# Four conditioned layers on one core: where GpSimd builds the last layer's parameters

### What does this kernel compute?

```python
# layer 1 (the second), its end
y = merged @ merge_w.T + merge_b
h = rmsnorm(y, norm_out_w)                  # y * rsqrt(mean(y*y) + 1e-6) * norm_out_w
h = gelu(h @ ffn_w1.T + ffn_b1)
y = h @ ffn_w2.T + ffn_b2 + x
# layer 2 (attention), its start
xn = layer_norm(x) * (1 + scale_msa) + shift_msa
q, k, v = rope(xn @ Wq), rope(xn @ Wk), xn @ Wv
attn = softmax(q @ k.T * scale)
# layer 3 (the last), its parameters: they depend on no activation
dt = exp(log_step); Lam_bar = exp((Lam_re + 1j*Lam_im) * dt)
B_bar = ((Lam_bar - 1) / Lam)[:, None] * (B_re + 1j*B_im)
```

### What was edited?

Parts 2 to 4 of `s5p` on GpSimd move from one pass to the next: with `ahead` 1 they run for the last element (7) in pass 6, ahead of that element's `root4` and of `xb` of element 6; with `ahead` 0 they run in pass 7, behind both, and ahead of `xb` of element 7. Parts 0 and 1 stay, and `ones` stays behind part 4. The steps that follow `bb_ready` are put later to match: PE's turns behind the last `f1` of element 7, DVE's copies behind the first `x3` of element 7, and SP takes the first of its two `nkeep` items ahead of its wait for `s5_done`. No computation is added or taken away.

```diff
 POOL_TURN = (
-    ("rgg", 0, 1), ("s5p", 1, 1), ("s5p", 2, 1), ("s5p", 3, 1), ("s5p", 4, 1), ("sgn", 1, 3), ("hw", 0, 2), ("sgn", 2, 3), ("rms", 0, 4), ("sgn", 3, 3), ("mx", 0, 5),
+    ("rgg", 0, 1), ("s5p", 1, 1), ("s5p", 2, 0), ("s5p", 3, 0), ("s5p", 4, 0), ("sgn", 1, 3), ("hw", 0, 2), ("sgn", 2, 3), ("rms", 0, 4), ("sgn", 3, 3), ("mx", 0, 5),
...
     ("root4", 0, 1), ("x1", 0, 3), ("x1", 1, 3), ("setup", 0, 4), ("mx", 1, 5), ("x1", 2, 3), ("x1", 3, 3), ("x2", 1, 2), ("xb", 0, 0), ("mx", 2, 5),
...
 PE_TURN = (
...
-    ("xoq", 3, 1), ("y2", 1, 0), ("yo", 2, 1), ("hq", 4, 0), ("xq", 0, 2), ("yo", 3, 1), ("hq", 5, 0), ("f1", 7, -2), ("y2", 2, 0), ("proj", 0, 2),
-    ("hq", 6, 0), ("turn2", 0, -1), ("s5p", 0, -1), ("hq", 7, 0), ("f2", 0, -2), ("y2", 3, 0), ("xq", 1, 2), ("f2", 1, -2), ("turn2", 1, -1), ("proj", 1, 2),
+    ("xoq", 3, 1), ("y2", 1, 0), ("yo", 2, 1), ("hq", 4, 0), ("xq", 0, 2), ("yo", 3, 1), ("hq", 5, 0), ("f1", 7, -2), ("s5p", 0, -2), ("y2", 2, 0), ("proj", 0, 2),
+    ("hq", 6, 0), ("turn2", 0, -1), ("hq", 7, 0), ("f2", 0, -2), ("y2", 3, 0), ("xq", 1, 2), ("f2", 1, -2), ("turn2", 1, -1), ("proj", 1, 2),
...
 DVE_TURN = (
...
-    ("x3", 0, -4), ("xw", 1, 1), ("stats", 0, 3), ("amax", 0, 1), ("qT", 2, 0), ("xw", 2, 1), ("x3", 1, -4), ("s5p", 0, -3), ("niv", 1, 0),
+    ("x3", 0, -4), ("s5p", 0, -4), ("xw", 1, 1), ("stats", 0, 3), ("amax", 0, 1), ("qT", 2, 0), ("xw", 2, 1), ("x3", 1, -4), ("niv", 1, 0),
...
-SP_BESIDE = ((("dup", 0, 0), ("dup", 1, 0)), (("nkeep", 0, 0), ("nkeep", 1, 0)))
+SP_BESIDE = ((("dup", 0, 0), ("dup", 1, 0), ("nkeep", 0, 0)), (("nkeep", 1, 0),))
```

### What does the profiler show before the change?

How to read it: one execution, slowest core, us unless ns; L and a number is a source line. 1 busy time by engine, 2 the same in 40 slices (tenths; PEclk the granted TensorE clock), 3 DMA queues, 4 the chain that set the end, 5 groups by cost and what they waited for, 6 DMA issues and landing times. The chain is left out here.

```text
span 2033.6 us, 25679 instructions
## 1 busy us (share of the span) xinstructions
PE 1760.4 (87%) x8444; PEld 1055.6 (52%) x8463; DVE 1350.7 (66%) x2873; ACT 1107.3 (54%) x2117; POOL 621.5 (31%) x874
## 2 busy tenths in 40 slices
PE   2376677999999999578989999999999998599998
PEld 1154455667667666343435454545454435366666
DVE  5745888988886756257868686767677621675650
ACT  6534667877877653114675757575757572122221
POOL 0235655746744545410001010101010101344442
PEclk9756778999999999798999999999999999699999
DMA  9440000000000012203030303030303003100000
GB/s 374 122 142 1 18 10 19 19 1 19 14 1 14 19 29 62 54 1 62 5 68 2 68 2 67 3 67 3 65 4 65 5 6 104 42 11 21 11 21 21
DMA packets 94422, 83.57 MB, mean 41 GB/s; under 512 B 9881, under 2 KB 87842, under 8 KB 94034
## 3 DMA queue, kind: packets, MB, share of 16 engines
q1 hardware_dynamic: 94192, 81.91, 14.7%
q10 hardware_dynamic: 98, 0.03, 0.0%
HBM read 51.26 MB, written 5.09 MB: 28 GB/s over the span
## 5 line engine op out<-in xcount | busy, mean ns | idle before, releaser
L2183 DVE TENSOR_REDUCE l_small<-k_psum 128x1 f32<-128x512 f32 x512 | 329.2, 684 | 132.3 <-PE k_psum L2149 129.4
L1976 ACT ACTIVATE l_prob<-k_psum 128x512 f32<-128x512 f32 x512 | 286.4, 596 | 179.2 <-PE k_psum L2026 176.0
L1966 POOL TENSOR_TENSOR k_x_res<-k_x_res,k_arena_a 128x256 f32<-128x256 f32 x32 | 23.2, 726 | 466.9 <-DVE k_arena_a L2227 466.9
L2035 PE MATMUL k_psum<-l_prob,l_v 128*32 128x512 f32 x1024 | 138.1, 612 | 0.2
L2096 PE MATMUL k_psum<-k_arena_a,l_gu 128*128 128x256 f32 x512 | 133.8, 390 | 0.7 <-ACT l_gu L1992 0.7
L88 PE MATMUL k_psum<-l_turned_over,k_arena_a 128*128 128x512 f32 x256 | 120.4, 596 | 4.2 <-ACT l_gu L1992 4.2
L1461 PE MATMUL k_psum<-l_w_f,k_arena_b 128*128 128x256 f32 x512 | 121.9, 383 | 0.3 <-ACT k_arena_b L1274 0.3
L88 PE MATMUL k_psum<-k_arena_b,l_w_f 128*128 128x512 f32 x256 | 121.3, 601 | 0.0
L88 PE MATMUL k_psum<-l_hT,k_arena_b 128*128 128x512 f32 x256 | 115.8, 598 | 0.9 <-ACT l_hT L2432 0.9
L2486 PE MATMUL k_psum<-k_arena_b,l_gu 128*128 128x256 f32 x512 | 113.2, 379 | 1.5 <-DVE l_add L2541 1.5
L2096 PEld LDWEIGHTS k_psum<-k_arena_a,l_gu 128*128 128x128 f32 x512 | 96.8, 195 | 19.2 <-ACT l_gu L1992 1.5
(11 more groups left out here) (389 smaller groups left out, 3904.9 us busy)
## 6 DMA issues: line engine op xcount, KB each, us to landing
su_raw<-in_L_cond_wa SPq DMA_DIRECT2D x6, 1536.0 KB, 22.1
k_arena_b<-k_arena_c SPq DMA_DIRECT2D x32, 192.0 KB, 3.5
k_x_res<-in_x SPq DMA_DIRECT2D x1, 4096.0 KB, 19.5
k_arena_b<-k_arena_c SPq DMA_DIRECT2D x32, 128.0 KB, 3.2
out<-k_x_res SPq DMA_DIRECT2D x8, 512.0 KB, 2.9
l_mod_mlp<-mod SPq DMA_DIRECT2D x8, 384.0 KB, 3.6
l_qT<-k_arena_c SPq DMA_DIRECT2D x16, 192.0 KB, 3.6
l_kT<-k_arena_c SPq DMA_DIRECT2D x16, 192.0 KB, 3.3
```

The source lines that it names most:

```text
L1966: pool.tensor_tensor(x_tile(e, n), x_tile(e, n), add2[:], ALU.add).then_inc(x_ready.sem, 1)
L1976: act.activation(prob[:, s % 2, j, :], psum[:, 2 + n % 2, :], ACT.Exp, scale=float(HD) ** -0.5).then_inc(exp_ready.sem, 1)
L2035: last = pe.matmul(psum[j * BLOCK:(j + 1) * BLOCK, 4, :], v[e % 2][:, kt, at:at + BLOCK], prob[:, n % 2, j, :], start=(kt == 0), stop=(kt ...
L2183: dve.tensor_reduce(mx[:, n % T, n // T:n // T + 1], psum[:, n % 2, :], AX.X, ALU.max).then_inc(max_ready.sem, 1)
```

### How fast was the old version?

| | before |
| --- | --- |
| median of 3 executions | 2031.35 us (2030.01 to 2032.34) |
| profiled execution | 2035.37 us, its span 2033.6 us |
| PE busy | 1760.4 us (87%) |
| DVE busy | 1350.7 us (66%) |
| ACT busy | 1107.3 us (54%) |
| POOL busy | 621.5 us (31%) |

### Did it help?

The kernel needs nearly the same time, 0.43% less.

The changed kernel took 2022.23 us in the median (2020.32 to 2024.26, 5 executions) against 2030.01 (2028.02 to 2032.34, 5 executions) for the kernel before: a ratio of 0.9957 with a 95% interval of 0.9936 to 0.9978, 7.8 us less. The profiled execution took 2024.26 us, its span 2022.5.

A forecast was written before the change was run, and what follows sets the result against it. The prediction took the kernel, where the change acts, to be bound by a wait on GpSimd (20.15 us for TensorE). It summed 2031.35 - 20 - 2 + 0.5 to about 2010 us, range 2007 to 2015.

The forecast's parts named there:

- The root freed from the parameter chain: Second layer's last norm: GpSimd computes the root ahead of the chain's large parts, TensorE's turns start near 816.9, about 20 us gained.
- the recovered clock: Behind the idle stretch before TensorE's turns: most of the 12% missing from the granted clock returns, about 2 us more.
- The delayed work costs about half a microsecond: Last layer's chain and fill end near 855 us, in time; small turns and copies in a busier stretch may cost 0.5.
- The feared other way round: GpSimd runs its parts at half pace beside VectorE, 74 us instead of 37; time near 2038 us; slower has 0.02.

The follow-up runs named there:

- the second trace of the changed kernel: The changed kernel run again with nothing altered, beside two later runs: 2023.83 us (12 executions), ratio to the kernel before 0.9974.

### Why was the prediction wrong?

The forecast was 2010 us with a range of 2007 to 2015; the kernel took 2022.23. The main cause is a collision that the forecast left out. With the last layer's parameter chain the change also delays a fill of three rows of the attention's key tile, one GpSimd instruction of 6.92 us. It now ran beside five tiny VectorE operations on the attention's row maxima, and the first of them took 6.88 us instead of 0.18, while TensorE waited for the reductions behind them.

- **The root freed from the parameter chain: right.** The change lets GpSimd compute the root for the second layer's last norm ahead of the chain. It was forecast that TensorE's turns (transposes) of the normalised values come about 20 us earlier and that the recovered clock adds 2. Counted from GpSimd's last style root, an earlier operation that the change leaves alone, the turns came 18.6 us earlier and the first gelu behind them 20.8; TensorE was busy for 18.16 us in a stretch of 19.70 where it had done nothing. From the turns to that gelu it took 20.55 us at a granted clock of 1.00, and 22.76 at 0.89 before. Not all of these 2.2 us need be the clock's, since TensorE's turns of the parameter matrices, 0.85 us before, had left that stretch.
- **The delayed work costs about half a microsecond: this is the step that failed.** The chain and the fill were put at nothing, because they would end in time, and only the small turns and copies behind them at half a microsecond. So the delayed work was priced by its end alone. The chain and the fill were to end near 855 us, and the bias additions behind them about 9 us ahead of VectorE's first use of these; chain and fill ended at 853.59, the additions at 856.46, and that use came at 875.76, so nothing waited for their end. What the forecast left out is what GpSimd does to VectorE while it runs. The fill, which had run beside an idle VectorE, now fell on a chain of five tiny operations: the first took 6.88 us instead of 0.18, three of the others 0.58 to 0.65 beside GpSimd's additions, and all five 9.07 us instead of 1.01. TensorE idled 6.63 us and worked at a granted clock of 0.58 in the 5.90 us behind that. Between the first and the last gelu of the last batch element, 8.6 us of the 20.8 were lost, where half a microsecond had been allowed.
- **That this is the main cause is shown from both sides.** With the fill moved a few microseconds later, behind those operations, the changed kernel took 2012.22 us against 2023.83 for the changed kernel timed beside it, 17.3 under the kernel before and inside the range that had been forecast; with the fill cut into 16 pieces at its old place it took 2013.95. With a second fill put onto the same operations, the kernel before went from 2029.54 to 2043.81 us. The traces agree: from TensorE's turns to the start of the attention's own stage the changed kernel took 77.4 and 77.8 us in its two traces, 69.4 with the fill behind the operations, 68.8 with the fill in pieces, and 71.0 before the change.
- **The feared other way round did not come.** The strongest way to end slower was GpSimd at half pace beside a busy VectorE. From the chain's first step on 16 columns to the fill GpSimd took 846.67 - 818.95 = 27.7 us, where it had taken 826.04 - 796.22 = 29.8. VectorE paid, not GpSimd.
- **What stays open.** From the style root to the attention's own stage the two traces of the changed kernel show 12.2 and 11.8 us gained, the medians 7.8 and 5.7. Some 4 to 6 us are not found. With a second fill in the kernel before the medians, too, come out worse than the traces: 8.0 us lost in that stretch, 14.3 in the median. The only trace of the kernel before comes from an execution of 2035.37 us, 5.4 above its median of 2030.01. Behind the stretch it has 1125.9 us, the least of eight traces of seven kernels (up to 1128.9); ahead of the style root it has 783.3, where the eight took 770.8 to 784.0. So the 5.4 us may lie ahead of the root, but the kernel's usual length there is not known, and whether the change costs something there is not shown.

The Trainium skill, in its page "SBUF — State Buffer", section "Who interferes with whom", says that VectorE and GpSimd share one pair of ports into SBUF, as "an exclusive lock" that an instruction keeps to its end. The trace agrees: one operation was held for 6.88 us by one fill of 6.92, and took 0.47 us when the fill came in 16 pieces of 0.48.

### What carries over to other kernels?

When long GpSimd work is moved off one path, look at what VectorE runs where it lands. Its end and its slack are one part of the price; the longest single GpSimd instruction is the other, if VectorE then has short operations from SBUF to SBUF on a path that something waits for. Put such a fill beside work out of PSUM, or cut it into pieces. In a trace, a tiny operation with the duration of another engine's instruction is probably waiting, though it is counted as busy: VectorE counted as busy for 9.53 us of the 9.70 in which one operation of 0.18 us was held for 6.88.

### What did the runs show of the hardware?

- Which of VectorE's operations were held, and by what, went by their kind. Beside the whole fill, a tensor-scalar operation and a cast from SBUF to SBUF waited (6.44 to 7.01 us); a reduction (0.69) and a copy (0.40) out of PSUM did not, except where two reductions stood behind the held cast and ended with it. Operations with two inputs in SBUF ran at 0.17 us beside the pieces of the fill, which reads nothing, but took 0.62 to 0.65 while GpSimd's additions, which read SBUF, were running. The Trainium skill, in the same section "Who interferes with whom" of "SBUF — State Buffer", states both for operations with two inputs in SBUF, and these rows agree.
- The order of the recorded starts did not tell who gets through. In the second trace of the changed kernel VectorE's operation is recorded 0.06 us ahead of the fill (843.62 and 843.68 us) and still took 7.01 us.
- In the fills of this kernel the time went with the elements along a row, not with the partitions: three partitions of 8192 elements (bf16) took 6.92 us, three of 512 (bf16) 0.48, and 128 partitions of 1148 elements (fp32) 1.06.
